# Opening and recurrence of a Mamba-attention-FFN kernel in one program, with x loaded once

**Profiler page.** How to read it: one execution, slowest core, us unless ns; L and a number is a source line. 1 busy time by engine, 2 the same in 40 slices (tenths; PEclk the granted TensorE clock), 3 DMA queues, 4 the chain that set the end, 5 groups by cost and what they waited for, 6 DMA issues and landing times. The chain is left out here.

```text
span 874.9 us, 9561 instructions
## 1 busy us (share of the span) xinstructions
PE 696.6 (80%) x3013; PEld 342.3 (39%) x3013; DVE 611.0 (70%) x631; ACT 453.3 (52%) x673; POOL 457.0 (52%) x223
## 2 busy tenths in 40 slices
PE   0265588898899988999889878888997377999981
PEld 0122233333344333443334323346764114767730
DVE  3455399999998999989999996235562135666542
ACT  0176777484765847658477341654546113556520
POOL 7500199999998999989999998000000000000000
PEclk9986899999999999999999999999999699999996
DMA  7100455675756657566565662200000000000001
GB/s 114 16 0 0 166 208 214 224 237 204 260 198 234 220 201 259 198 238 213 204 252 211 227 228 74 49 0 1 1 2 1 13 17 2 1 2 1 2 1 53
DMA packets 32924, 103.80 MB, mean 119 GB/s; under 512 B 7250, under 2 KB 7896, under 8 KB 32856
## 3 DMA queue, kind: packets, MB, share of 16 engines
q1 hardware_dynamic: 31184, 102.32, 34.5%
q10 hardware_dynamic: 1224, 0.53, 0.5%
q0 software_dynamic: 448, 0.13, 0.1%
HBM read 100.87 MB, written 2.10 MB: 118 GB/s over the span
## 5 line engine op out<-in xcount | busy, mean ns | idle before, releaser
L730 POOL TENSOR_TENSOR hc<-hh,cc 128x1024 f32<-128x1024 f32 x128 | 299.5, 2359 | 11.6 <-DVE hh L693 6.4
L489 PE MATMUL py<-hc,w_cst 128*128 128x512 f32 x512 | 240.6, 597 | 6.7 <-DVE yg L701 4.6
L693 DVE TENSOR_TENSOR_SCAN hh<-da,pb 128x1024 f32<-128x1024 f32 x72 | 164.6, 2286 | 2.8 <-ACT da L608 0.4
L741 POOL TENSOR_TENSOR dbu<-bb,dtu 128x1024 f32<-128x1024 f32 x56 | 132.1, 2359 | 61.4 <-DVE dtu L669 61.4
L489 PEld LDWEIGHTS py<-hc,w_cst 128*128 128x128 f32 x512 | 96.7, 190 | 107.7 <-issue 88.6
L693 DVE TENSOR_TENSOR_SCAN hh<-pb,dbu 128x1024 f32<-128x1024 f32 x56 | 127.5, 2278 | 9.6 <-ACT pb L608 5.2
L608 ACT ACTIVATE pb<-dt,w_aneg 128x1024 f32<-128x1024 f32 x56 | 62.6, 1117 | 87.5 <-DVE hh L693 86.4
L688 DVE TENSOR_TENSOR pb<-pb,dtu 128x1024 f32<-128x1024 f32 x72 | 87.6, 1217 | 2.8 <-DVE dtu L669 1.3
L608 ACT ACTIVATE da<-dt,w_aneg 128x1024 f32<-128x1024 f32 x72 | 81.3, 1140 | 0.3
L1303 POOL MEMSET wa<- 128x128 f32 x4 | 0.6, 204 | 137.1 <-POOLq L1076 137.1
L478 PE MATMUL pb<-bc,w_sel 128*128 128x512 bf16 x144 | 43.7, 385 | 27.7 <-DVE hh L693 27.7
(11 more groups left out here) (263 smaller groups left out, 1087.3 us busy)
## 6 DMA issues: line engine op xcount, KB each, us to landing
cc<-scr SPq DMA_DIRECT2D x128, 512.0 KB, 4.2
bb<-scr SPq DMA_DIRECT2D x56, 512.0 KB, 4.7
xx<-in_x SPq DMA_DIRECT2D x1, 1024.0 KB
xx<-in_x SPq DMA_DIRECT2D x8, 128.0 KB
scr<-bcf SPq DMA_DIRECT2D x8, 128.0 KB, 4.3
xst<-in_x SPq DMA_DIRECT2D x2, 512.0 KB, 6.2
out<-yy SPq DMA_DIRECT2D x4, 256.0 KB, 3.8
w<-in_ffn_w SPq DMA_DIRECT2D x6, 64.0 KB, 2.4
```

The costliest lines, as they stand in the source:

```text
L489: nc.tensor.matmul(py[:, half(h)], ident, hc[u % NHC][:, half(h)], start=(n == 0), stop=(n == NS - 1)).then_inc(hc_used, 1)
L693: nc.vector.tensor_tensor_scan(hh[u % NHH][:, :], decay[:, :], drive[:, :], 0.0, ALU.mult, ALU.add).then_inc(scan_done, 1)
L730: nc.gpsimd.tensor_tensor(hc[u % NHC][:, :], hh[u % NHH][:, :], cc[u % NCC][:, :], ALU.mult).then_inc(hc_done, 1)
L741: nc.gpsimd.tensor_tensor(dbu[k % NDB][:, :], bb[k % 2][:, :], dtu[q % 2][:, :], ALU.mult).then_inc(pooled_done, 1)
```

**Timings so far.**

| | us |
|---|---|
| time, median of 3 runs (lowest, highest) | 873.31 (871.71, 876.36) |
| profiled execution, its own time | 876.94 |
| its span in the profile | 874.9 |
| busy: TensorE / VectorE / ScalarE / GpSimd | 696.6 / 611.0 / 453.3 / 457.0 |
| DMA traffic | 103.80 MB |

**Computes.**

```python
x = x + conv(gn(x))                  # gn: normed over groups of 2 channels and all tokens
t = tokens(x)
t = t + attn(ln(t)); t = t + ffn(ln(t))          # causal attention; 33 selected expert steps

def conv(x):                         # x1: (B, L, 64); x2: channel 8*x+y moved to 8*y+x
    x1, x2 = ln(x, gamma, beta), ln(shuffle(x), gamma, beta)
    xm = m(x1) + x1 * s1 + m(x2) + x2 * s2
    return ln(xm, gamma, beta) @ W_p.T + b_p

def m(x):                            # Mamba, d_inner 128, 16 states
    xi, z = split(x @ W_in.T)
    u = silu(causal_conv4(xi) + conv_b)
    dt, B, C = split(u @ W_x.T); dt = softplus(dt @ W_dt.T + b_dt)
    h[t] = exp(dt * A) * h[t-1] + (dt * u) * B[t]          # for each of the 16 states
    return ((sum_n h * C) + u * D_skip) * silu(z) @ W_out.T
```

**Modification.** The first program is gone; its work stands at the head of `build_scan`, in that program's own buffers. x is loaded once, as two pairs of batches, into a tile that the attention stage uses too (it loaded x again before). The first pair is normed in halves, and batch 0 goes straight to `xs`. The channel shuffle is made by permuting the columns of the weights (`mixed`), so that a shuffled sequence has the plain rows with gamma and beta permuted. The other sequences' inputs come by an affine map on GpSimd and two DMA copies each. For sequence 0, dt is made before B and C, and VectorE does a part of the copies that ScalarE did. ScalarE's table sets are loaded by name at some places. The code of the masks is made by GpSimd in the attention stage.

```diff
@@ build_prepare: removed as a whole @@
@@ build_scan @@
+        dev_at = [[t[:, h * HALF:(h + 1) * HALF] for h in range(2)] for t in (pb[0], py)]
+        def xs_at(s):
+            return ((s % 2) * B + s // 2) * XW
         def pe_x(pe, s, h):
             atleast(pe, px_free[h], freed(s, 0))
-            nc.tensor.matmul(px[h][:, :], w["wca"][:, :], xs[:, at + 3:at + 3 + HALF], start=True, stop=False)
+            if s == 0:
+                pe.wait_ge(lo_set, h + 1)
+                pe.wait_ge(hi_set, h + 1)
+                pe.wait_ge(rs_done, h + 1)
+            elif h == 0:
+                pe.wait_ge(xs_in[s], 32)
+            nc.tensor.matmul(px[h][:, :], w["wca"][:, s % 2, :], xs[:, at + 3:at + 3 + HALF], start=True, stop=False)
+        early = [(nat[:, NCA, :], 128, w["wca"][:, 0, :], 1.0), (nat[:, NCB, :], 128, w["wcb"][:, 0, :], 1.0),
+                 (vecs[:, :], 6, w["vcol"][:, 0, :], 1.0), (nat_dt, 128, wdtT, 1.0), (nat[:, NBC, :], 128, w["wbc"][:, :], 0.5)]
+        later = [(win[:, 1, :], 128, w["wg"][:, 0, :], 1.0), (nat[:, NO, :], 128, w["wo"][:, :], 0.25),
+                 (svec, 2, w["scol"][:, :], 1.0)]
+        mixed = [(nat2[:, 0, :], 128, w["wca"][:, 1, :], 1.0), (nat2[:, 1, :], 128, w["wcb"][:, 1, :], 1.0),
+                 (nat2[:, 2, 0:C], 128, w["wg"][:, 1, :], 1.0), (nat2[0:6, 3, :], 6, w["vcol"][:, 1, :], 1.0)]
+        WDT = len(early)
+        turns = early + [None] + mixed + later
         @block.tensor
-            for piece in (pe_x, pe_bc, pe_bc_less_hi, pe_bc_less_mid, pe_dt, pe_dt_add):
-                for h in range(2):
-                    piece(pe, 0, h)
+            pe_pair(pe, 0)
+            for n in range(WDT + 1):
+                pe_turn(pe, n)
+            [for h in range(2), each:] pe_dev(pe, 0, h)
+            pe_pair(pe, 1)
+            [each h:] pe_var(pe, 0, h); then pe_dev(pe, 1, h)
+            for n in range(WDT + 1, WDT + 5):
+                pe_turn(pe, n)
+            [each h:] pe_x(pe, 0, h)
+            for n in range(WDT + 5, len(turns)):
+                pe_turn(pe, n)
+            [each h:] pe_dt(pe, 0, h); then pe_bc(pe, 0, h)
+            pe_late(pe)
+            pe_wp(pe)
+            [each h:] pe_var(pe, 1, h); then pe_bc_less_hi, pe_dt_add, pe_bc_less_mid(pe, 0, h)
         @block.scalar
-            for piece in (act_x, act_hi, act_mid, act_lo, act_dt, act_one, act_ln, act_dt_out):
+            act.preload_act_table_set("natural_log_exp_and_others")
+            group(0)                                   # Ln and Exp of the group's variance
+            [each h:] square(0, h)
+            group(1)
+            [each h:] log(0, h) and inverse(0, h)      # Ln; Exp with scale -0.5
+            [each h:] raised(h)                        # batch 0 to xs[64:128]
+            [each h:] square(1, h)
+            act.preload_act_table_set("exp_and_others")
+            [each h:] act_x(act, 0, h)
+            nc.scalar.activation(w["aneg"][:, :], a_log, ACT.Exp).then_inc(a_exp, 1)
+            for piece in (act_dt, act_one, act_hi, act_ln):
                 for h in range(2):
                     piece(act, 0, h)
+            [each h:] log(1, h)
+            act.preload_act_table_set("exp_and_others")
+            [each h:] inverse(1, h); then act_dt_out(act, 0, h)
         @block.vector
-            for piece in (dve_u, dve_lost, dve_dtu):
+            dve_stats(dve, 0)
+            [four products nat = win * conv_w]
+            dve_group(dve, 0)
+            dve_stats(dve, 1)
+            [each h:] dve_normed(dve, 0, h)
+            for n in range(WDT + 1):
+                dve_turned(dve, n)
+            dve_group(dve, 1)
+            [each h:] dve_normed(dve, 1, h)
+            for h in range(2):
+                dve_zn(dve, 0, h)
+                dve_lowered(dve, h)                    # batch 0 to xs[0:64]
+            for n in range(WDT + 1, len(turns)):       # two loops
+                dve_turned(dve, n)
+            [each h:] dve_u(dve, 0, h)
+            [late weights: dve_late x4, wp, bp]
+            [each h:] dve_lost(dve, 0, h); copies to bcf, bc3; dve_zn(dve, 1, h); dve_dtu(dve, 0, h)
         @block.gpsimd
+            [memsets, 10 DMA issues, the columns of the weights permuted to nat2, w_less, w_sel]
+            def affine(p, kind):
+                if kind and p == 0:
+                    pool.wait_ge(turn_out, WDT + 5)
+                pool.wait_ge(zn_done, 2 * p + 2)
+                nc.gpsimd.tensor_scalar(aff[p][kind][:, :], zn[p][:, :], w["vcol"][:, kind, 3:4], w["vcol"][:, kind, 4:5],
+                                        ALU.mult, ALU.add).then_inc(aff_done, 1)
+            affine(0, 1)
+            affine(0, 0)
+            [w_skip, w_dskd]
+            affine(1, 0)
+            affine(1, 1)
             for u in range(2):
                 pool_drive(pool, u)
         @block.sync
+            xd = inp["x"].rearrange("(p r) c h w -> p (r c) (h w)", r=2)
+            for p in range(2):
+                sp.dma_start(w["xst"][:, p * L:(p + 1) * L], xd[p, :, :]).then_inc(x_in[p], 16)
+            [W_in, conv_w, six vectors as rows of vecs, A_log]
+            def spread(s):
+                b, kind = s // 2, s % 2
+                p, rows = b // 2, slice(C * (b % 2), C * (b % 2) + C)
+                sp.wait_ge(aff_done, 2 * p + (1 if kind != p else 2))
+                sp.wait_ge(pad_set, 1)
+                sp.dma_start(xs[0:C, xs_at(s) + 3:xs_at(s) + 3 + L], aff[p][kind][rows, :]).then_inc(xs_in[s], 16)
+                sp.dma_start(xs[C:128, xs_at(s) + 4:xs_at(s) + 4 + L], aff[p][kind][rows, :]).then_inc(xs_in[s], 16)
+            for s in (1, 3, 2):
+                spread(s)
             sp_scratch(sp, 0)
             for u in range(UNITS):
+                if u == 4:
+                    for s in range(4, NSEQ):
+                        spread(s)
                 sp_c(sp, u)
@@ build_attend @@
-            for r in range(2):
-                sp.dma_start(xst[C * r:C * r + C, :] ..., inp["x"] ...).then_inc(xst_in, 16)
-            sp.wait_ge(xst_in, 32)
+            [the two mask DMAs; the code of the masks on gpsimd]
         @block.scalar
         def _(act):
+            act.preload_act_table_set("natural_log_exp_and_others")
             act_norm(act, 0)
             act_norm(act, 1)
             at.act_all(act, 0)
```

More of the change, by code:

```diff
@@ L410, in full, with bc_at, wait_bc @@
         def full(s, piece):
-            return 7 * s - (1 if s else 0) + (outs_before(s - 1) if s else 0) + piece
+            if s == 0:
+                return {X: 1, DT: 2, ADD: 3}[piece]
+            return 7 * s - 4 + outs_before(s - 1) + piece
+        def bc_at(s, h):
+            return px[h][:, :] if s else pb[1][:, h * HALF:(h + 1) * HALF]
+        def wait_bc(eng, s, h, piece):
+            if s:
+                eng.wait_ge(px_full[h], full(s, piece))
+            else:
+                eng.wait_ge(bc0_full[h], piece - X)
         def full_gate(q):
@@ new lines, in build_scan @@
+        wdtT = yg[0][0:DR, 640:768]
+        wpg, wpT = yg[0][:, 768:896], yg[0][:, 896:1024]
+        sval = sb("sval", [2, 1])
+        mixed_done, wp_out = sem("mixed_done"), sem("wp_out")
+        a_in, bc0_full = sem("a_in"), [sem(f"bc0_full{h}") for h in range(2)]
+        stats, mv = sb("stats", [128, 2, 2, 6]), sb("mv", [128, 2, 2])
+        gm, gdev, grs = sb("gm", [128, 2]), sb("gdev", [128, 2]), sb("grs", [128, 2])
+        z0, zn = [dbu[p] for p in range(2)], [hh[p] for p in range(2)]
@@ new lines, in build_scan @@
+        sq, sd = [dt[1], u2[1]], [dtu[1], yg[1]]
+        aff = [[hc[0], hc[1]], [dt[1], dtu[1]]]
+        dev_at = [[t[:, h * HALF:(h + 1) * HALF] for h in range(2)] for t in (pb[0], py)]
+        var_at = [[px[h][:, :] for h in range(2)], [pb[0][:, h * HALF:(h + 1) * HALF] for h in range(2)]]
+        pg = [dev_at[p][0][:, 0:2] for p in range(2)]
+        ones_set, pad_set, nat_set = sem("ones_set"), sem("pad_set"), sem("nat_set")
+        cst_in, win_in, vec_in, act_w_in, late_in, s_in = (
+            sem("cst_in"), sem("win_in"), sem("vec_in"), sem("act_w_in"), sem("late_in"), sem("s_in"))
@@ new lines, in build_scan @@
+        x_in = [sem(f"x_in{p}") for p in range(2)]
+        scaled, turned, turn_out, s_spread, vec_used = sem("scaled"), sem("turned"), sem("turn_out"), sem("s_spread"), sem("vec_used")
+        a_exp, stats_done, aggr_done, pair_done, gn_chain = (
+            sem("a_exp"), sem("stats_done"), sem("aggr_done"), sem("pair_done"), sem("gn_chain"))
+        gsd_done, grs_done, z0_done, dev_done, sq_done, var_done = (
+            sem("gsd_done"), sem("grs_done"), sem("z0_done"), sem("dev_done"), sem("sq_done"), sem("var_done"))
@@ L428, in build_scan @@
+        sd_done, rs_done, zn_done, lo_set, hi_set, aff_done = (
+            sem("sd_done"), sem("rs_done"), sem("zn_done"), sem("lo_set"), sem("hi_set"), sem("aff_done"))
+        xs_in = [sem(f"xs_in{s}") for s in range(NSEQ)]
```

(216 more changed lines are left out.)

426 lines of the change are left out of this document (140 added, 286 removed).

**Effect.** The edit saved 6.8% of the run time.

| | before | after |
|---|---|---|
| time, median of 4 runs (lowest, highest), us | 874.84 (871.71, 878.97) | 814.53 (811.98, 822.02) |
| span of the profiled execution, us | 874.9 | 810.2 |
| ratio (95% interval) | | 0.9321 (0.9274 to 0.9368) |

The kernel before was run once more beside the kernel after, hence its 874.84 us. The kernel is 60 us faster. 837 us was forecast, with a range down to 824, so the direction held and the size was too small by 22 us.

A forecast was written before the change was run, and what follows sets the result against it. GpSimd, 381 of 390 us busy, was taken to set the pace, so the end moves with its start: 873.3 - 31 (earlier start) + 2 (copies) - 7.5 (table loads) = 837 us, range 824 to 850.

The forecast's parts named there:

- the path runs through the opening: Ahead of the recurrence: a chain from the load of x through statistics, norms and turned weights sets when GpSimd can start.
- GpSimd start at 74 us: Start of the recurrence: GpSimd's first product near 74 us instead of 104.8, 31 us gained.
- The arrival of x: Start of the opening: x loaded once instead of twice arrives near 10 us, where VectorE had it at 27.8.
- The first product of sequence 0: Opening: two batches normed first, in halves, and fewer weight turns put this product at 40 us, 37 earlier.
- From that product to the first scan: End of the opening: savings and added work leave 29.3 us at 31, so the first scan comes near 71.
- Making dt before B and C: Between first product and first scan: losing the split of B and C ahead of dt saves about 6 us.
- GpSimd was to start 3 us behind the first scan: Start of the recurrence: two affine maps of the second pair precede GpSimd's first product, near 74 us after a scan near 71.
- The bound of 2.35 us per map: GpSimd's affine maps before its first product: up to 2.35 us each, the time of its product.
- The copies of the other inputs: Copies for other sequences, 3.5 MB, cross the loads of B and C: 2 us lost.
- The tables: Norms behind the recurrence: one set holding Ln and Exp, loaded while ScalarE waits, saves about 7.5 us.
- The mask code: Moved to GpSimd when it has nothing else to do: no cost.

**Why the prediction had the right sign and too small a size.**

**The main cause of the 60 us is that the recurrence starts 57.5 us earlier**, GpSimd's first product at 47.3 us instead of 104.8. GpSimd has almost no slack from there on (busy 381 of 390 us in the middle of the recurrence before), so an earlier start is a shorter kernel. Set against the kernel before measured beside each, the kernel took 18.7 us more with the shuffled copy of x loaded again, 23.0 us more with every sequence's input made and copied before the first sequence, and 49 us more with both and the attention stage's table loads put back. In this last kernel GpSimd's first product came at 90.3 us: two parts of the change, x loaded once and the first sequence started alone, carry 43.0 of the 57.5 us. A part of that belongs to the copies that bring the other inputs into place (about 13 us), which the kernel before did not have. That the path runs through the opening, which the prediction said, was right.

The prediction had GpSimd start at 74 us; it started 26.7 us sooner. Of these, 4.8 lie in the arrival of x, 11.5 from there to the first product, 6.1 from that to the first scan, and 4.3 in GpSimd's place beside the scan.

**The arrival of x was put at 10 us; it was 5.2** (27.8 before). The prediction argued from one load instead of two. The form of the second load cost more than its bytes: the same megabyte loaded again in one piece made the first statistics wait until 13.0 us, in eight loads of 8 partitions each until 23.8 us. And the first statistics need only the first half of x, 512 KB.

**The first product of sequence 0 was put at 40 us; it came at 23.7. This is the step that failed.** 30 us were set for the stretch from the arrival of x to that product, and it took 18.5 (49.4 before). The prediction named the reasons (two batches instead of four, halves, fewer turns) but gave the stretch as one number that stood on no row: the term was mis-sized by 11.5 us, and it is the largest single part of the miss. In the trace, deviations of the first pair start at 13.7 us and the product stands 10.0 us later, with TensorE busy 8.6 of those 10 us. Its granted clock reads 1.00 there, yet the first four wide passes ran at half the speed of later ones, so a granted clock of 1.00 does not say that TensorE is at its upper level:

```profile
13.74 3.78 PE L315 MATMUL pb<-dbu,w_cst 128*128 128x512 f32 x4
...
19.86 1.88 PE L315 MATMUL py<-dbu,w_cst 128*128 128x512 f32 x4
```

Before, the same stretch took 38 us, from 39.2 to 77.2, with the clock down to 0.60 in its second half, where VectorE (14.8 of 20.1 us busy) and ScalarE (16.5) wrote the inputs of all sequences, with the copies of turned weights in between, while TensorE was busy for only 4.9 us.

**From that product to the first scan 31 us were forecast; it took 24.9** (29.3 before). The pieces, before and after:

| to | before, us | after, us |
|---|---|---|
| second half of u on VectorE | 7.10 | 5.35 |
| product for dt | 4.95 | 0.05 |
| Ln | 7.41 | 8.39 |
| first sum for dt | 0.64 | 2.07 |
| first exp(dt*A) | 7.94 | 4.33 |
| first scan | 1.25 | 4.73 |

Making dt before B and C saved 4.9 us, as was argued (about 6). The work put in between did cost: 1.0 and 1.4 us up to the sum for dt, in whose stretches the late weights and the second pair's variances now stand, and 3.5 us ahead of the scan, where VectorE now copies parts of B and C and norms the second pair. The first exp came 3.6 us sooner, and the forecast had nothing for that: the table load of 1.28 us that stood just ahead of it is now made while TensorE multiplies, and the four pairs of passes for dt took 3.6 us in all and not 6.0. These two rows show the first pair, before and then after.

```profile
97.27 2.07 PE L461 MATMUL px<-ex,w_cst 128*128 128x512 f32 x2 [6.06 <-ACT px L582]
```

```profile
39.58 1.02 PE L229 MATMUL px<-ex,w_cst 128*128 128x512 f32 x2
```

What the forecast left out is TensorE's clock at the places where the chain waits for it. In the first row of the table, too, a double pass of 512 columns took 1.13 us where it had taken 2.05. The clock was not at its upper level all the way: from 29.1 us to the scan it was granted at 0.84 to 0.85, and the four passes for the variances of the second pair took 3.6 us, where four such passes take 1.9 at the upper level. A kernel whose TensorE stood idle for 17.7 us ahead of the first product shows the price: in it the first row of the table took 8.35 us instead of 5.35.

**GpSimd was to start 3 us behind the first scan; it started 1.3 us ahead.** Its affine maps took 1.19 us each. The bound of 2.35 us per map came from a product of two tiles, and a map reads one.

**The copies of the other inputs were to cost 2 us against the loads of B and C.** The recurrence did get 2.0 us longer from GpSimd's first product to the attention stage (446.4 to 448.4 us), but the copies are not shown to be the cause: with all of them made before the first sequence that stretch took 449.3 us, and 450.9 us where the shuffled load and the table loads were back too. GpSimd waited for TensorE's sums 4.8 us before, 6.6 us after, and 7.0 and 8.5 us in those two kernels; why is open.

**The tables were to save 7.5 us; they saved 6.3 to 7.7.** In two kernels without the set loaded by name the attention stage was 130.9 and 129.4 us long against 123.9, at granted clocks of 0.97 and 0.98 against 1.00, and with 0.8 us less of the stall told next; the times themselves are too uncertain to tell. But the attention stage gained only 4.9 us over the kernel before (128.8 us). The mask code, which was said to cost nothing as GpSimd was idle there, cost 1.4 us by slowing two sums of VectorE: with it held back they were fast again and the stage was 122.5 us long. 4.9 and 1.4 make 6.3, the lower of the two figures.

**What is left of the 60 us**, about 10, belongs to parts that no run undid: weights moved behind the first products, fewer writes by ScalarE and VectorE, dt ahead of B and C, and no boundary between two programs. They were not taken apart. With the three parts undone, the first product still came 13.2 us sooner than before (64.0 against 77.2) and GpSimd's 14.5 us sooner (90.3 against 104.8), so most of it lies ahead of the first product; 4.5 us of it were lost again in the recurrence, which took 450.9 us against 446.4.

**What to carry to other kernels.**

Where one engine is busy from its first operation to nearly its last, look for the time of that first operation and trace what it waits for; here 57.5 of 60 us lay there. Start the recurrence on the first sequence alone, and let the others' inputs come while it runs. Load a permuted input plainly and permute the weights instead, above all where the permuted load touches few partitions at a time. Ask also at which clock TensorE will stand when the chain waits for it: here the products ran at the higher of its two levels (2.4 GHz) where it had regular work ahead of them, a pair in 1.13 us, and at the lower one (1.2 GHz) after a stretch of little work, a pair in 2.05 us.

**What the runs showed of the hardware that was not expected.**

**GpSimd's small operations hold up VectorE's.** In the attention stage of the kernel after, VectorE adds za, a bias and x. Its first sum begins during a sum of GpSimd on one partition only:

```profile
504.65 1.50 POOL L1253 TENSOR_TENSOR flags<-flags 1x627 f32<-1x627 f32 x1
504.79 1.92 DVE L1286 SCALAR_TENSOR_TENSOR t<-za,w_bp,w_xst 128x512 f32<-128x512 f32 x1
506.23 1.58 POOL L1255 TENSOR_TENSOR w_code<-flags,w_cst 1x627 f32<-1x627 f32 x1
506.63 0.68 DVE L1284 TENSOR_TENSOR za<-l_s,lsd 128x512 f32<-128x512 f32 x1
507.34 1.02 DVE L1286 SCALAR_TENSOR_TENSOR t<-za,w_bp,w_xst 128x512 f32<-128x512 f32 x1
509.00 0.75 DVE L1286 SCALAR_TENSOR_TENSOR t<-za,w_bp,w_xst 128x512 f32<-128x512 f32 x1
```

It takes 1.92 us instead of 0.75, and ends about half a microsecond behind GpSimd's. The operation between, which reads PSUM and one tile of SBUF, keeps its 0.68 us. With the mask code held back all four sums take 0.75 us:

```profile
503.93 0.75 DVE L1287 SCALAR_TENSOR_TENSOR t<-za,w_bp,w_xst 128x512 f32<-128x512 f32 x1
504.60 0.68 DVE L1285 TENSOR_TENSOR za<-l_s,lsd 128x512 f32<-128x512 f32 x1
505.31 0.75 DVE L1287 SCALAR_TENSOR_TENSOR t<-za,w_bp,w_xst 128x512 f32<-128x512 f32 x1
```

The Trainium skill ("SBUF — State Buffer", section "SBUF: two separate sides") says that VectorE and GpSimd share a pair of ports, which one of them holds for a whole instruction, and that a VectorE operation with two SBUF inputs, or in a two-port mode, needs it. The trace agrees for the sum, which has two, and for the operation between, which has one. The kernel before seems to have had the same stall in its opening, where its mask code ran beside the group norm: the first two of these took 3.52 us together, and the third 0.80 us.

```profile
37.27 3.52 DVE L240 TENSOR_SCALAR z<-xx,gstat,grs 128x1024 f32<-128x1024 f32 x2 [1.88 <-ACT grs L173]
...
45.22 0.80 DVE L240 TENSOR_SCALAR z<-xx,gstat,grs 128x1024 f32<-128x1024 f32 x1
```

In the kernel with the shuffled copy loaded again, two such operations took 3.14 us beside a copy by GpSimd, where the kernel after takes 0.96 us for them:

```profile
27.78 3.14 DVE L661 TENSOR_SCALAR dbu<-w_xst,gm,grs 128x512 f32<-128x512 f32 x2
```

```profile
28.30 1.88 POOL L805 CAST w_sel<-w_cst 128x2048 bf16<-128x2048 f32 x1
```

These operations read one tile each, so two SBUF inputs are not what they have in common with the sums, and no run took GpSimd's work away from beside them: the cause is likely here, not shown.

**Many loads into few partitions were slower than one into many.** One load of 1 MB into 64 partitions ran at 170 to 239 GB/s, the same bytes as eight loads into 8 partitions each at 52 to 123 GB/s. Both rates count everything that the DMA engines moved at the time. With the eight loads, about half of the DMA time was busy.
